# Experts phase: combining two sets ahead, choosing on raw logits, two banks for logits and ranks, one expert number per tile

### What does this kernel compute?

```python
def _ffn(xn, rw, W1, W2):
    ms = jnp.mean(xn * xn, axis=-1, keepdims=True)
    h = xn * jax.lax.rsqrt(ms + RMS_EPS) * rw
    return jax.nn.silu(h @ W1) @ W2
gates = jax.nn.softmax(xf @ router_w, axis=-1)          # 14 routed experts
top_v, top_i = jax.lax.top_k(gates, TOP_K)              # TOP_K = 2
masked = jnp.zeros_like(gates).at[jnp.arange(N)[:, None], top_i].set(top_v)
masked = masked / (masked.sum(axis=-1, keepdims=True) + EPS)
routed = jax.vmap(lambda rw_, W1_, W2_: _ffn(xf, rw_, W1_, W2_))(rms_w, w1, w2)
routed_out = jnp.einsum('end,ne->nd', routed, masked)
shared = jax.vmap(lambda rw_, W1_, W2_: _ffn(xf, rw_, W1_, W2_))(rms_w_s, w1_s, w2_s).sum(0)
return (routed_out + shared).reshape(B, T, D)           # 2 shared experts
```

### Which lines change?

The projection and the mean square of a set are made two sets ahead, each group in its own PSUM bank, and GpSimd takes the inverse roots of a set after a whole set's sends. The two largest experts are found on the raw router logits by comparison with zero after subtracting the maximum; exp and the gates' normalisation come after the index. The offset of each expert's list is the starting value of the count. Logits and ranks use two PSUM banks by turns, the shared experts' hidden rows one pair of banks instead of two. Group 6 of the shared experts moves from the end to the last set. TensorE loads one expert number per tile instead of six per six tiles. The diff, cut to its core and with less indentation:

```diff
-    X4, DOWN, TURN, ROUTE = 4, 5, 6, 7
-    R_COLS, CNT_COL = 128, 128 + SB * E_ROUTED
+    X4, TURN, ROUTE, DOWN, UP = 0, 2, 3, 5, 6
...
-    LATE = NG - 2
+    LATE = NG - 1
...
+    power(2)
+    power(3)
...
     for s in range(NSET):
-        if s + 1 < NSET:
-            power(2 * s + 2)
         pool.wait_ge(index_ok, s + 1)
+        pool.wait_ge(gates_ok, s + 1)
         pool.wait_ge(x4n_ok, 2 * s + 2)
-        send(s, range(GB))
-        if s + 1 < NSET:
-            power(2 * s + 3)
-        send(s, range(GB, SB))
+        send(s)
+        if s + 2 < NSET:
+            power(2 * s + 4)
+            power(2 * s + 5)
 
...
     def combine(g):
         pe.wait_ge(z_ok, NH * (g + 1))
-        if g > 1:
-            pe.wait_ge(x4_ok, g)
+        if g >= 2:
+            pe.wait_ge(x4_ok, g - 1)
...
     def route(g):
 
         pe.wait_ge(hT_ok, g + 1)
-        if g >= 2:
-            pe.wait_ge(index_ok, g // 2)
+        if g >= 4:
+            pe.wait_ge(index_ok, g // 2 - 1)
...
-            mm = pe.matmul(PS[:, ROUTE, col:col + E_ROUTED], hT[g % 4][:, b * S:(b + 1) * S], router[:, :], start=True, stop=True)
+            mm = pe.matmul(PS[:, ROUTE + g // 2 % 2, col:col + E_ROUTED], hT[g % 4][:, b * S:(b + 1) * S], router[:, :], start=True, stop=True)
...
     def up(g, e):
         pe.wait_ge(hT_ok, g + 1)
-        if g > 0:
-            pe.wait_ge(silu_ok, 2 * g - 1 + e)
+        if 2 * g + e > 0:
+            pe.wait_ge(silu_ok, 2 * g + e)
         for h in range(NHID):
-            mm = pe.matmul(PS[:, 2 * e + h, :], w1[:, E_ROUTED + e, h * 128:(h + 1) * 128], hT[g % 4][:, :], start=True, stop=True)
+            mm = pe.matmul(PS[:, UP + h, :], w1[:, E_ROUTED + e, h * 128:(h + 1) * 128], hT[g % 4][:, :], start=True, stop=True)
...
-        r = PS[:, ROUTE, R_COLS:R_COLS + SB * E_ROUTED]
+        r = PS[:, ROUTE + s % 2, R_COLS:R_COLS + SB * E_ROUTED]
...
-    pe.wait_ge(small_loaded, 32)
+    pe.wait_ge(out_loaded, 16)
     combine(0)
     combine(1)
-    for g in (0, 1):
-        turn_rows(g)
-        route(g)
+    pe.wait_ge(small_loaded, 16)
+    turn_rows(0)
+    route(0)
+    turn_rows(1)
+    route(1)
+    combine(2)
+    combine(3)
     pe.wait_ge(scaled, 2)
     pe.wait_ge(shared_loaded, 16 * 4)
     pe.wait_ge(cuts, 2)
+    pe.wait_ge(consts_f, 3)
     for s in range(NSET):
-        more = s + 1 < NSET
-        if more:
-            combine(2 * s + 2)
-            up(2 * s, 0)
+        up(2 * s, 0)
+        count_before(s)
+        up(2 * s, 1)
+        if s + 1 < NSET:
             turn_rows(2 * s + 2)
-            up(2 * s, 1)
-            combine(2 * s + 3)
-            count_before(s)
             route(2 * s + 2)
             down(2 * s)
             turn_rows(2 * s + 3)
+            route(2 * s + 3)
             up(2 * s + 1, 0)
-            route(2 * s + 3)
+            if s + 2 < NSET:
+                combine(2 * s + 4)
             up(2 * s + 1, 1)
+            if s + 2 < NSET:
+                combine(2 * s + 5)
             down(2 * s + 1)
         else:
-            count_before(s)
+            down(2 * s)
...
     for i in range(ROUTED_TILES + 3):
-        if i % LOADED == 0 and i < ROUTED_TILES:
-            _, found = nc.values_load_multi_w_load_instructions(tile_w[0:1, i:i + LOADED], engines=(mybir.EngineType.PE,),
-                                                                min_val=0, max_val=E_ROUTED - 1)
-            expert |= dict(zip(range(i, i + LOADED), found))
         if i < ROUTED_TILES:
+            expert[i] = nc.values_load(tile_w[0:1, i:i + 1], engines=(mybir.EngineType.PE,), min_val=0, max_val=E_ROUTED - 1)
             turn_tile(i)
         if 0 <= i - 1 < ROUTED_TILES:
             up_tile(i - 1)
...
+    pe.wait_ge(y_ok, ROUTED_TILES)
     for g in range(LATE, NG):
...
+    keep_x4(2)
+    keep_x4(3)
     for s in range(NSET):
+        silu(2 * s, 0)
         exp(s)
         if s + 1 < NSET:
-            keep_x4(2 * s + 2)
-            silu(2 * s, 0)
             keep_hT(2 * s + 2)
-            silu(2 * s, 1)
-            keep_x4(2 * s + 3)
+        silu(2 * s, 1)
+        if s + 1 < NSET:
             keep_hT(2 * s + 3)
             silu(2 * s + 1, 0)
+            if s + 2 < NSET:
+                keep_x4(2 * s + 4)
             silu(2 * s + 1, 1)
+            if s + 2 < NSET:
+                keep_x4(2 * s + 5)
...
+    def at_zero(source, found):
+
+        step(dve.scalar_tensor_tensor(out=ranked[:, :, :], in0=source, scalar=0.0, in1=rank[:, :].unsqueeze(1).to_broadcast([S, SB, E_ROUTED]),
+                                      op0=ALU.is_equal, op1=ALU.mult))
         step(dve.tensor_reduce(pick[:, :], ranked[:, :, :], AX.X, ALU.max))
...
+        step(dve.tensor_tensor(found, ranked[:, :, :], spread(pick[:, :]), ALU.is_equal))
+
+    def choose(s):
+        normed = PS[:, ROUTE + s % 2, 0:SB * 16].rearrange("p (b e) -> p b e", e=16)[:, :, 0:E_ROUTED]
         dve.wait_ge(router_raw, 2 * (s + 1))
...
+        step(dve.tensor_reduce(lmax[:, :], normed, AX.X, ALU.max))
+        if s > 0:
+            dve.wait_ge(rank_raw, s)
+        step(dve.tensor_tensor(under[:, :, 0:E_ROUTED], normed, spread(lmax[:, :]), ALU.subtract))
+        at_zero(under[:, :, 0:E_ROUTED], first)
+        step(dve.scalar_tensor_tensor(out=rest[:, :, :], in0=first, scalar=SMALLEST, in1=under[:, :, 0:E_ROUTED], op0=ALU.mult, op1=ALU.add))
+        step(dve.tensor_reduce(under[:, :, E_ROUTED], rest[:, :, :], AX.X, ALU.max))
+        step(dve.tensor_tensor(under2[:, :, :], rest[:, :, :], spread(under[:, :, E_ROUTED]), ALU.subtract))
+        at_zero(under2[:, :, :], second)
+        dve.tensor_tensor(both[:, :, :], first, second, ALU.add).then_inc(both_ok, 1)
         dve.wait_ge(rms_ok, 2 * (s + 1))
...
+        dve.tensor_tensor(shifted[:, :, :], under[:, :, :], rms[:, s * SB:(s + 1) * SB].unsqueeze(2).to_broadcast([S, SB, E_ROUTED + 1]), ALU.mult)\
+            .then_inc(shifted_ok, 1)
 
     def places(s):
         dve.wait_ge(rank_raw, s + 1)
...
+        r = PS[:, ROUTE + s % 2, R_COLS:R_COLS + SB * E_ROUTED].rearrange("p (b e) -> p b e", e=E_ROUTED)
+        step(dve.tensor_tensor(spots[:, :, :, :], r.unsqueeze(2).to_broadcast([S, SB, 2, E_ROUTED]), choice[:, :, :, :], ALU.mult))
+        step(dve.tensor_reduce(picked[:, :, :], spots[:, :, :, :], AX.X, ALU.add))
         dve.tensor_copy(index[:, s * SB:(s + 1) * SB, :], picked[:, :, :]).then_inc(index_ok, 1)
+
+    def gates(s):
+
+        dve.wait_ge(gexp_ok, s + 1)
+        e2 = gexp[:, :, E_ROUTED]
+        step(dve.tensor_reduce(gsum[:, :], gexp[:, :, 0:E_ROUTED], AX.X, ALU.add))
+        step(dve.tensor_scalar(gsum_eps[:, :], gsum[:, :], GATE_EPS, 1.0, ALU.mult, ALU.add))
+        step(dve.tensor_tensor(both_sum[:, :], gsum_eps[:, :], e2, ALU.add))
+        step(dve.reciprocal(rows[s][:, :, 0, D + 1], both_sum[:, :]))
+        dve.tensor_tensor(rows[s][:, :, 1, D + 1], rows[s][:, :, 0, D + 1], e2, ALU.mult).then_inc(gates_ok, 1)
+
+    def keep_count(s):
         step(dve.tensor_reduce(chosen_new[:, :], both[:, :, :].rearrange("p b e -> p e b"), AX.X, ALU.add))
         dve.tensor_tensor(chosen[:, :], chosen[:, :], chosen_new[:, :], ALU.add).then_inc(chosen_ok, 1)
...
+    dve.tensor_copy(chosen[0:1, :], e_base_i[:, :]).then_inc(consts_f, 1)
...
     mean_square(0)
+    mean_square(1)
     norm_rows(0)
-    mean_square(1)
     norm_rows(1)
     gate_z(2)
+    gate_z(3)
     dve.wait_ge(shared_loaded, 16 * 4)
     scale_weights(range(E_ROUTED, NE))
+    mean_square(2)
+    mean_square(3)
     for s in range(NSET):
-        more = s + 1 < NSET
+        choose(s)
+        if s > 0:
+            add_shared(2 * s - 1)
+        if s + 1 < NSET:
+            norm_rows(2 * s + 2)
+        places(s)
+        if s + 1 < NSET:
+            norm_rows(2 * s + 3)
         gates(s)
-        if more:
-            mean_square(2 * s + 2)
-            norm_rows(2 * s + 2)
-            gate_z(2 * s + 3)
-        places(s)
-        if more:
-            mean_square(2 * s + 3)
-            norm_rows(2 * s + 3)
-            if s + 2 < NSET:
-                gate_z(2 * s + 4)
-            add_shared(2 * s)
-            add_shared(2 * s + 1)
+        keep_count(s)
+        add_shared(2 * s)
         if s == 0:
             dve.wait_ge(w1_loaded, 16)
-        if more:
+        if s + 1 < NSET:
             scale_weights(range(s * 5, min(s * 5 + 5, E_ROUTED)))
+        if s + 2 < NSET:
+            gate_z(2 * s + 4)
+            gate_z(2 * s + 5)
+            mean_square(2 * s + 4)
+            mean_square(2 * s + 5)
...
```

More of the change, by code:

```diff
@@ L1855, in experts_phase @@
     NSET = B // SB
-    X4, DOWN, TURN, ROUTE = 4, 5, 6, 7
-    R_COLS, CNT_COL = 128, 128 + SB * E_ROUTED
+    X4, TURN, ROUTE, DOWN, UP = 0, 2, 3, 5, 6
+    R_COLS = 128
+    SMALLEST = -3.0e38
     RING = 16
     LOADED = 6
-    LATE = NG - 2
+    LATE = NG - 1
     with ExitStack() as ctx:
@@ L1878, in experts_phase @@
```

(109 more changed lines are left out.)

### What did one profiled run look like?

How to read it: one execution, slowest core, us unless ns; L and a number is a source line. 1 busy time by engine, 2 the same in 40 slices (tenths; PEclk the granted TensorE clock), 3 DMA queues, 4 the chain that set the end, 5 groups by cost and what they waited for, 6 DMA issues and landing times. The chain is left out here.

```text
span 1887.6 us, 31847 instructions
## 1 busy us (share of the span) xinstructions
PE 1457.5 (77%) x9832; PEld 1071.8 (57%) x9832; DVE 1266.7 (67%) x3277; ACT 719.9 (38%) x2323; POOL 803.6 (43%) x934
## 2 busy tenths in 40 slices
PE   4777868778478899999578873999999976654876
PEld 3656656666356566666456652555555554433665
DVE  4877877778467788887376645999898843332444
ACT  2443434444267777777333321221211122202332
POOL 0443424344111222221133337899999613344552
PEclk8999989999699999999766766999999978777899
DMA  5000000000799800000000014222121030002224
GB/s 165 1 0 0 0 0 0 0 0 0 152 205 205 142 0 0 0 0 0 14 25 27 26 28 106 48 47 47 47 53 42 0 93 23 23 28 68 73 72 142
DMA packets 113859, 89.89 MB, mean 48 GB/s; under 512 B 15073, under 2 KB 105063, under 8 KB 111490
## 3 DMA queue, kind: packets, MB, share of 16 engines
q1 hardware_dynamic: 109250, 80.61, 19.5%
q0 software_dynamic: 4544, 8.47, 1.4%
HBM read 43.63 MB, written 46.33 MB: 48 GB/s over the span
## 5 line engine op out<-in xcount | busy, mean ns | idle before, releaser
L1751 PE MATMUL PS<-x3T,c_diag 128*64 128x256 f32 x1024 | 249.0, 386 | 0.0
L1832 DVE SCALAR_TENSOR_TENSOR grown<-x3T,decay_now,PS 128x256 f32<-128x256 f32 x512 | 211.9, 476 | 41.0 <-PE PS L1736 32.3
L428 POOL TENSOR_TENSOR scored<-lifted,is_type 128x512 f32<-128x512 f32 x64 | 81.4, 1272 | 300.1 <-ACT lifted L362 300.1
L1751 PEld LDWEIGHTS PS<-x3T,c_diag 128*64 128x64 f32 x1024 | 130.3, 137 | 78.2 <-issue 0.9
L1665 POOL TENSOR_TENSOR bd_diag<-bd_part,same_batch 128x512 fp32r<-128x512 f32 x128 | 158.3, 1271 | 1.3
L939 ACT ACTIVATE weight<-PS,head_nmax 128x128 f32<-128x128 f32 x512 | 145.2, 385 | 19.1 <-DVE head_nmax L1072 19.1
L1736 PE MATMUL PS<-x_part,bd_diag 128*128 128x256 f32 x512 | 95.2, 309 | 36.0 <-POOL bd_diag L1665 35.0
L303 PE MATMUL PS<-ident,ac 128*128 128x128 f32 x512 | 72.8, 294 | 58.4 <-ACT v_tok L354 58.3
L369 ACT ACTIVATE prob<-logit,neg_max 128x128 f32<-128x128 f32 x128 | 50.0, 392 | 175.3 <-DVE neg_max L482 175.3
L1736 PEld LDWEIGHTS PS<-x_part,bd_diag 128*128 128x128 f32 x512 | 69.4, 191 | 80.4 <-issue 55.5
L1783 ACT ACTIVATE x_part<-x_in 128x2048 fp32r<-128x2048 f32 x16 | 30.6, 1911 | 213.3 <-PE PS L1736 194.4
(11 more groups left out here) (353 smaller groups left out, 3776.5 us busy)
## 6 DMA issues: line engine op xcount, KB each, us to landing
rows_d<-no_row SPq DMA_DIRECT2D x7, 3640.0 KB, 43.1
x_in<-xn_d SPq DMA_DIRECT2D x64, 256.0 KB, 4.0
xnT<-rows_d SPq DMA_DIRECT2D x78, 65.0 KB, 1.9
xn_d<-xn SPq DMA_DIRECT2D x16, 256.0 KB, 2.2
gateT<-y_d SPq DMA_DIRECT2D x16, 256.0 KB, 5.6
rows_d<-no_row SPq DMA_DIRECT2D x1, 3705.0 KB, 42.5
xT<-in_xT SPq DMA_DIRECT2D x1, 2048.0 KB, 8.3
mask<-in_mask SPq DMA_DIRECT2D x1, 2048.0 KB, 18.1
```

The lines of the kernel that those rows point to most:

```text
L428: pool.tensor_tensor(scored[s][:, :, 0:2, :], lifted[s][:, :, :, :], is_type[s][:, :, 0:2, :], ALU.mult)\
L1751: mm = pe.matmul(PS[0:WIDE, 4 + 2 * k + g // 2, (g % 2) * DI:(g % 2 + 1) * DI], c_diag[k][:, at:at + WIDE], state[j % RING][:, g, :], star ...
L1832: ins = dve.scalar_tensor_tensor(out=grown[:, g, :], in0=state[(j - 1) % RING][:, g, :], scalar=decay_now[k][:, g, tt:tt + 1], in1=PS[:, 2 ...
```

### What were the times without the change?

| | |
|---|---|
| time, median of three | 1886.53 us (1885.85 to 1892.99) |
| profiled execution: own time / span | 1889.39 / 1887.6 us |
| TensorE matmul busy | 1457.5 us (77%) |
| VectorE busy | 1266.7 us (67%) |
| GpSimd busy | 803.6 us (43%) |
| ScalarE busy | 719.9 us (38%) |
| granted TensorE clock, mean | 0.888 |

### What was expected?

The prediction took GpSimd's sends, waiting on a serial TensorE and VectorE loop, to pace the routing stage. Routing 53, tiles 20 and end 6 us off 1886.5 gave about 1808 us, between 1788 and 1842.

### Faster or slower?

The kernel now needs 4.0% less time.

The changed kernel takes 1812.11 us (median of four runs, 1807.95 to 1816.65) against 1887.55 us before, a ratio of 0.9596 with a 95% interval of 0.9564 to 0.9628. The two profiled spans, 1887.6 and 1814.9 us, are 72.7 us apart.

The account below looks back on a forecast made before the run.

Parts of the forecast that it names:

- GpSimd's sends set the pace: Routing stage: a set's sends need about 20 us but sets come 40 to 48 us apart, GpSimd waiting for the next index.
- The forecast of 29, 29 and 26 us per set: Routing stage: periods between sets' sends fall to these from 45.08, 47.88 and 40.21 us, gaining 49 us.
- the guess that the clock rises: Routing stage: TensorE's own 31.34 us per set period at a clock of 0.79 become less if that clock rises.
- The first set: 4 us forecast: Routing stage: 4 us more gained from the first set, making 53 us with the 49 us of the periods.
- The tiles: 20 us forecast: Tiles: single loads probably fit behind queued matmuls, though not always, taking back 20 of 27 us idle in twelve gaps.
- The feared way to a slower kernel: Tiles: 2.25 us is unhidden fixed latency paid by each of 78 tiles; 175 us replace 27, time about 1976 us.
- The end: 6 us forecast: End: one shared group fewer remains and the 5.58 us down-projection at 1876.20 leaves the path, 6 us.
- its largest term: Routing stage: 53 us gained, 49 us from the three periods and 4 us from the first set.

### Why was the prediction right?

The forecast was 1808 us, between 1788 and 1842; measured were 1812.

**The main cause: the order of the routing stage.** Of the 72.7 us between the profiles, 52.9 lie between the first sends of the first and the last set. With the old order alone put back, and the new choice, banks and loads kept, the kernel takes 1858.2 us, 46 us more than the whole change, and the sets come 46.75, 48.03 and 36.72 us apart, nearly as before. With the old choice alone put back it takes 1824.0 us, 12 us more. Whole times hold the four earlier phases too, and these end between 1518.4 and 1526.5 us in the eight profiled executions, though no edit touches them. The experts phase by itself (from the load of `W_out`; one execution of each kernel) shows the causes more cleanly:

| kernel | first to last set's first send, us | experts phase to the end, us |
|---|---|---|
| before | 133.17 | 362.8 |
| changed | 80.31 | 291.1 |
| changed, old order put back | 131.50 | 340.4 |
| changed, old choice put back | 85.80 | 296.4 |
| changed, roots behind eight sends | 106.00 | 315.8 |
| changed, shared sum ahead of the choice | 92.51 | 303.3 |
| changed, batched loads in the tiles | 80.08 | 306.6 |
| changed, no loads in the tiles | 80.35 | 274.5 |

The last two kernels have the routing stage of the changed one, and repeat its 80.31 us within 0.3. So the order is worth 51.2 us of that stage and the choice 5.5. The banks by turns were not undone by themselves.

The forecast said that GpSimd's sends set the pace, because the projection, the root and the choice of a set all follow the sends of the set before. That was right of the roots, and not all of it: GpSimd is busy 18.68 us in a period of 48 and idle for long stretches. (The forecast also took 1712.36 us for the start of the last send; it is the fifteenth, the sixteenth starts at 1713.62, so the sends are 1.31 us apart and not 1.22. Nothing in its sum hangs on this.) The loop in the trace of the kernel before, for one period (timeline: start us, us, engine, line, operation; in brackets the idle time before and what ended it):

```profile
1615.81 1.04 POOL L1986 TENSOR_TENSOR moe_rrms<-moe_meps,moe_minus_half 128x4 f32<-128x4 f32 x1
...
1616.95 1.23 DVE L2262 TENSOR_TENSOR moe_rows<-moe_x,moe_rrms 128x1024 f32<-128x1024 f32 x1 [10.75 <-POOL moe_rrms L1986]
...
1622.56 1.73 PE L2040 MATMUL PS<-moe_router,moe_hT 128*128 128x14 f32 x8
...
1632.65 0.69 DVE L2312 TENSOR_TENSOR cond_tok<-cond_tok,PS 128x512 f32<-128x512 f32 x1 [12.61 <-PE PS L2058]
...
1634.57 0.27 DVE L2278 TENSOR_TENSOR moe_logit<-PS,moe_rms 128x112 f32<-128x112 f32 x1
...
1641.36 1.04 POOL L1986 TENSOR_TENSOR moe_rrms<-moe_meps,moe_minus_half 128x4 f32<-128x4 f32 x1 [13.44 <-DVE moe_meps L2257]
...
1651.93 0.27 DVE L2300 TENSOR_TENSOR moe_spot<-PS,moe_e_base 128x112 f32<-128x112 f32 x1 [6.94 <-PE PS L2071]
```

The first send of the set before was at 1605.92. The root of the next set's second group waits for eight sends (1615.81), and VectorE waits 10.75 us for the root. The router's logits are there at 1624.29 (1622.56 + 1.73), yet the choice begins at 1634.57: VectorE stands 12.61 us in front of a down-projection whose sum comes first in its order. Then the root of the set after it (1641.36) waits for the whole choice, and the count, which VectorE needs for the index (6.94 us of waiting), stands on TensorE behind that set's transpose and projection. The waits follow one another on GpSimd, VectorE and TensorE, which are busy 18.68, 15.28 and 31.34 of the 48 us. Each of the first two was put back alone in the changed kernel: with the roots behind eight sends the three periods grow by 25.7 us (the kernel by 27), with the sum ahead of the choice by 12.2 us (the kernel by 18). The last links, root behind choice and count behind projection, were not put back by themselves. With all of them gone TensorE is busy 24.36 of 27 us.

**The forecast of 29, 29 and 26 us per set** was close: 27.95, 27.11 and 25.25. It rested on TensorE's own work in one period, 31.34 us at a clock of 0.79, and on the guess that the clock rises. It rose to 0.94, and about the same matmuls (158 and 155 in the records) took 24.36 us; four matmuls of a shared expert, for example, took 3.62 us at 1619.14 before and take 1.96 us at 1597.86 after. The clock was part of the gain here: with fewer waits TensorE also did the same work faster.

**The first set: 4 us forecast, 1.5 us lost.** This step failed. From the start of the experts phase to the first send it takes 37.56 us after the change and 36.06 before. With the old order and the rest of the change kept the first index is ready 32.75 us into the phase, 3.0 us earlier than before (35.75), so the shorter way to the index gave most of what was forecast. The new prologue takes half of that back: it projects two further groups ahead of the first choice, and TensorE's 5.49 us of that projection and the squares behind it stand between the first logits (1542.5 us) and the choice (1549.15 us). And the forecast did not count that a send also needs the gates, which are written after the index now, behind one more normalising (timeline of VectorE after):

```profile
1557.92 0.17 DVE L2308 CAST moe_index<-moe_picked 128x16 uint32<-128x16 f32 x1
1558.00 1.22 DVE L2274 TENSOR_TENSOR moe_rows<-moe_x,moe_rrms 128x1024 f32<-128x1024 f32 x1
...
1560.15 0.17 DVE L2318 TENSOR_TENSOR moe_rows<-moe_rows,moe_gexp 128x8 f32<-128x8 f32 x1
```

The send starts at 1561.41, 3.3 us after the index; before, it started 0.3 us after it. No run moved the gates alone.

**The tiles: 20 us forecast, 16.1 measured,** by another mechanism than the one named, so the nearness of the two numbers is in part luck. The forecast let most of the twelve gaps behind batched loads (27.0 us) vanish behind queued matmuls. They vanished as gaps, but the single loads are not hidden: each tile takes TensorE 1.51 us now, (1785.87 - 1669.44) / 77, instead of the 1.21 us between the old gaps, and without any loads it takes 1.21 us again. 0.30 x 78 = 23.4 us, so the loads as such gave back about 4 us. A second part is that each gap cost more than its idle time. The tile with the gap of 2.58 us, at full clock, lasted 1795.90 - 1791.82 = 4.08 us, 0.29 us more than 1.21 and the gap; twelve times, about 3.5 us:

```profile
1791.82 0.60 PE L2117 MATMUL PS<-moe_w,xnT 128*128 x2
...
1795.66 0.30 PE L2111 MATMUL PS<-ident,xnT 128*128 128x128 f32 x1 [2.58 <-issue]
1795.90 0.69 PE L2117 MATMUL PS<-moe_w,xnT 128*128 x2
```

A third part is the clock. Before, the engine came out of three of the twelve gaps at half clock, as here after 2.72 us (windows of the tiles before, with the granted clock third from the end):

```profile
1750.00:1770.00 20.00, 15.27 (x108) 13.51 (x108) 9.30 (x24) 7.95 (x24) 11.80 (x12) 1.00 0.30 81
1770.00:1785.00 15.00, 11.80 (x59) 10.03 (x60) 4.66 (x12) 4.25 (x13) 6.88 (x7) 0.75 0.24 68
```

The clocks of 0.75, 0.91 (1785 to 1800 us) and 0.66 (1815 to 1820 us) mean 7.5, 2.7 and 3.4 us at the lower of the two levels (0.5), which cost at most half of that, about 7 us by this estimate. After the change the clock is 1.00 in every such stretch but the first 3 us. The three parts make about 14 of the 16.1 us; 2 us stay open, and no run changed the clock by itself. With the batched loads put back alone the kernel takes 1829.7 us, 17.6 us more, 14.5 of them in the tiles, with 26.6 us of gaps and clocks down to 0.89. With no loads at all it takes 1799.3 us, 12.8 us less than with single ones, and then GpSimd's scatters, 1.29 us apart, are the limit.

The feared way to a slower kernel, 2.25 us paid by each tile, did not come: a single load takes 0.302 us and lengthens a tile by 0.30 us.

**The end: 6 us forecast, 4.7 measured.** Before, the second of two late down-projections took 5.58 us, and VectorE's additions stood still for 4.37 us of it:

```profile
1881.88 0.69 DVE L2312 TENSOR_TENSOR cond_tok<-cond_tok,PS 128x512 f32<-128x512 f32 x1 [4.37 <-PE PS L2058]
```

The forecast took the whole 5.58 us. One late group is left, and its projection is done before the additions reach it. This was read from the two traces; the moved group was not undone by itself.

The sum came out near because its largest term had the right cause; the routing stage gave 4 us more than forecast, and the first set, the tiles and the end together about 11 us less.

### What carries over to other kernels?

In a loop over sets that passes through several in-order engines, follow one set around: what sets the period is the sum of the places where an item stands behind another set's long job in some engine's queue, even though no engine is busy throughout. Moving those few instructions ahead of the long job brought nine times what shortening the computation between them did (51.2 against 5.5 us of the routing stage), and shortening alone left the periods nearly unchanged (131.5 us against 133.2). What is taken off the path to one result can still stand on the path to its use: the gates, moved behind the index, now hold the first send 3.3 us. A lead of two sets also has a price in the prologue (1.5 us to the first index here); whether letting the first set's choice go before the projections for later sets saves it was not tried. And where the stages before a change vary from execution to execution, compare the changed stage from its own start.

### What did the runs show of the hardware?

The gaps of the batched form are nearly the batch's own work in TensorE's queue. The source view of the load's line, before and after (duration min/median/max in ns):

```profile
L2147 PEldq FUSED_REGOPS  x78: 146/146/165, 1703.5 to 1845.6; - x78
L2147 PEldq SEQ_ASSERT  x78: 18/18/32, 1703.7 to 1845.8; - x78
L2147 PEldq TENSOR_LOAD <-moe_tile_w x13: 817/1012/1707, 1702.5 to 1843.4; - x13
```

```profile
L2156 PEldq TENSOR_LOAD <-moe_tile_w x78: 297/302/499, 1654.3 to 1783.7; - x78
L2156 PEldq FUSED_REGOPS  x78: 146/151/165, 1654.8 to 1784.1; - x78
L2156 PEldq SEQ_ASSERT  x78: 18/18/32, 1655.1 to 1784.3; - x78
```

Six numbers in one load take 1.01 us, six single loads 1.8; on top come 0.15 us of register work and 0.02 us of bounds check per number in both. That makes 2.0 us per batch, close to the mean gap of 2.25 us, and 0.47 us per single number, of which 0.30 us show in the tile's length. The batch is cheaper in TensorE's queue, but it is paid in one piece in which the array runs dry, and after three of twelve such pieces the clock goes down. The Trainium skill, on the page "DMA: Bandwidth & Descriptors", section "Latency and other measured facts", gives a floor of about 600 ns for a `tensor_load` and says that the compiler unrolls four times by default to amortise it; the trace has 302 ns for the single load here, and the measurement decides. On the page "TensorE: Matmul & The Clock Gate", section "HAM oscillation — how this bites in real kernels", the Trainium skill describes a kernel whose TensorE is throttled again in each wait for a transfer and starts the next stretch cold; its waits are given as about 3 to 5 us. The trace before shows the like behind three of its twelve gaps, which are shorter (1.8 to 2.75 us), with a clock of 0.75 in the 15 us that hold the end of one of 2.72 us, and not behind the other nine.
